# A recurrent gate over 1024 steps: the loop over bodies of 32 steps written out in full

**Profiler page.** The page is one execution under the profiler, slowest core; times in us unless marked ns, Lnnn a source line. Parts: engine busy times, 40 slices in busy tenths (PEclk is TensorE's granted clock), DMA queues, the critical chain, the costliest instruction groups (busy, mean ns, idle before and its releaser), DMA issues.

```text
span 2258.0 us, 162741 instructions
## 1 busy us (share of the span) xinstructions
PE 2064.0 (91%) x62504; PEld 1955.2 (87%) x62504; DVE 2058.4 (91%) x17923; ACT 1298.7 (58%) x8721; POOL 333.7 (15%) x785
## 2 busy tenths in 40 slices
PE   8999999999999999999999999999999999999987
PEld 8888888888888888888888888888888888888886
DVE  8999899999999999999999999999999999999988
ACT  5555555555555555555555555555555555555554
POOL 3111111111111111111111111111111111111110
PEclk9999999999999999999999999999999999999995
DMA  1000000000000000000000000000000000000000
GB/s 55 23 23 14 23 17 20 23 14 23 23 14 23 14 23 23 13 23 23 14 23 14 23 23 14 23 21 16 23 14 23 23 14 23 18 18 23 14 18 13
DMA packets 20724, 45.68 MB, mean 20 GB/s; under 512 B 2608, under 2 KB 2608, under 8 KB 20016
## 3 DMA queue, kind: packets, MB, share of 16 engines
q1 hardware_dynamic: 19584, 35.66, 4.7%
q10 hardware_dynamic: 432, 0.02, 0.0%
HBM read 18.89 MB, written 16.78 MB: 16 GB/s over the span
## 4 chain that ended last, share of the span: by engine, by line
DVE 46%; PE 39%; ACT 8%; issue 7%; DMA 0%; POOLq 0%; DVEq 0%
PE set_bank L339 38%; DVE aux_bank L534 20%; DVE aux_bank L524 15%; ACT aux_bank L409 8%; DVE aux_s L534 4%; DVE hist L471 4%; DVE hist L477 4%; PE in_bank L293 1%; PE set_bank L302 0%; DMA wz_whole<-wz_dram 0%; DVE wz_rest L454 0%; DVE wh_rest L454 0%; DVE zpart L500 0%; DVE wz_part L459 0%; DVE xpart L466 0%
## 5 line engine op out<-in xcount | busy, mean ns | idle before, releaser
L339 PE MATMUL set_bank<-hist,wh_part 128*128 128x24 bf16 x49152 | 1405.4, 173 | 173.4 <-DVE hist L477 163.7
L339 PEld LDWEIGHTS set_bank<-hist,wh_part 128*128 128x128 bf16 x49152 | 1306.6, 96 | 270.2 <-DVE hist L477 262.4
L409 ACT ACTIVATE aux_bank<-aux_bank 128x8 f32<-128x8 f32 x3072 | 497.8, 162 | 894.4 <-DVE aux_bank L524 894.3
L524 DVE TENSOR_REDUCE aux_bank<-set_bank 128x8 f32<-128x24 f32 x3072 | 588.7, 192 | 180.6 <-PE set_bank L339 147.9
L293 PE MATMUL in_bank<-xpart,wz_part 128*128 128x128 bf16 x9072 | 677.0, 218 | 0.0
L477 DVE TENSOR_TENSOR hist<-hist 128x8 f32<-128x8 f32 x4092 | 616.0, 162 | 0.0
L534 DVE TENSOR_TENSOR_SCAN aux_bank<-aux_bank,zu 128x16 f32<-128x16 f32 x3072 | 594.8, 194 | 1.7
L471 DVE TENSOR_TENSOR hist<-hist 128x8 f32<-128x8 f32 x4092 | 575.6, 161 | 0.0
L415 ACT ACTIVATE hist<-aux_bank 128x8 f32<-128x8 f32 x3072 | 539.3, 176 | 51.8
L293 PEld LDWEIGHTS in_bank<-xpart,wz_part 128*128 128x128 bf16 x9072 | 522.6, 96 | 0.0
L248 POOL TENSOR_TENSOR zpart<-zpart 128x128 f32<-128x128 f32 x504 | 201.8, 400 | 883.7 <-DVE zu L481 878.7
(11 more groups left out here) (31 smaller groups left out, 67.1 us busy)
## 6 DMA issues: line engine op xcount, KB each, us to landing
xpart<-x_dram SPq DMA_DIRECT2D x64, 256.0 KB, 2.7
y_dram<-ybuf SPq DMA_DIRECT2D x64, 256.0 KB, 2.2
wz_whole<-wz_dram SPq DMA_DIRECT2D x4, 256.0 KB, 4.7
wh_whole<-wh_dram SPq DMA_DIRECT2D x4, 256.0 KB, 5.9
alpha_s<-alpha_dram ACTq DMA_DIRECT2D x1, 2.0 KB, 4.0
hist<-h_dram ACTq DMA_DIRECT2D x1, 16.0 KB, 4.4
bias_s<-bias_dram ACTq DMA_DIRECT2D x1, 2.0 KB, 4.7
```

The source lines that it names most:

```text
L339: mm = pe.matmul(part_sets(j), w_block("h", w, j, k), upper(hist[:, before, :, cols(k)]), start=False, stop=(i == FINAL[j]), skip_group_ch ...
L409: nc.scalar.activation(gate_pairs(j)[:, 1::2], aux[j][:, SUM_AT:SUM_AT + B], ACT.Sigmoid)\
L524: dve.tensor_reduce(aux[j][:, SUM_AT:SUM_AT + B], part_sets(j).rearrange("p a c -> p c a"), AX.X, ALU.add).then_inc(pre_sum[j], 1)
```

**Timings so far.**

- time, median of 3 (lowest to highest): 2258.95 us (2256.0 to 2260.86)
- span of the profiled execution: 2258.0 us
- PE, PEld busy: 2064.0 us (91%), 1955.2 us (87%)
- DVE busy: 2058.4 us (91%)
- ACT, POOL busy: 1298.7 us (58%), 333.7 us (15%)
- chain that ended last, by engine: DVE 46%, PE 39%, ACT 8%, issue 7%
- instructions: 162741

**Reference program.**

```python
Wh = W[:, :D]
Wz = W[:, D:]
leak = 1.0 - alpha

def step(h, z_t):
    gate = jax.nn.sigmoid(h @ Wh.T + z_t @ Wz.T + b)
    h_new = jnp.tanh(h * leak + gate * z_t)
    return (h_new, h_new)
_, hs = jax.lax.scan(step, h_t, jnp.swapaxes(z, 0, 1))
...
x = x + _L0_cond_ref(cond_1024, x, L0_cond_W, L0_cond_b, L0_cond_alpha)
```

**Patch.** Every engine's loop is replaced by Python's own loop over all 32 bodies, so that each body is in the program by itself; the step numbers in the waits and in the DMA addresses become constants. The work of a body, its order and its waits stay.

```diff
         def x_steps(at):
 
-            return bass.ds(at * COLS, BLK * COLS)
+            return slice(at * COLS, (at + BLK) * COLS)
...
-        def bodies(engine_type, eng, emit):
-
-
-
-            with nc.Fori(0, BODIES - 1, engines=(engine_type,), hint_back_edge=True) as n:
-                emit(eng.snap(n * BODY), eng.snap(n * 16), False)
-            emit((BODIES - 1) * BODY, (BODIES - 1) * 16, True)
+        def bodies(emit):
+            for n in range(BODIES):
+                emit(n * BODY, n * 16, n == BODIES - 1)
...
-            bodies(mybir.EngineType.PE, pe, emit)
+            bodies(emit)
```

More of the change, by code:

```diff
@@ L198, in emit @@
                         .then_inc(stored_y[parity], 16)
-            bodies(mybir.EngineType.SP, sp, emit)
+            bodies(emit)
             for parity in range(2):
@@ L282, in emit @@
                         add_y(parity, q)
-            bodies(mybir.EngineType.Pool, pool, emit)
+            bodies(emit)
         @block.tensor
@@ L442, in emit @@
                         copy_z(1 - parity, q)
-            bodies(mybir.EngineType.Activation, act, emit)
+            bodies(emit)
         @block.vector
@@ L585, in emit @@
                         split_x(parity, [r], q)
-            bodies(mybir.EngineType.DVE, dve, emit)
+            bodies(emit)
 def kernel(x, cond_1024, L0_cond_W, L0_cond_b, L0_cond_alpha):
```

**Estimate beforehand.** The prediction took the ring through TensorE, VectorE and ScalarE as the bound, with TensorE's jump back adding to it: 2258.95 - 12.4 (edges) - 1 (opening-load stalls) = 2245.5 us, range 2236 to 2253.

**Effect.** New time over old: 0.9882, so faster.

| | before | after |
|---|---|---|
| time, median (lowest to highest) | 2257.64 us (2256.0 to 2260.86) | 2231.3 us (2231.01 to 2231.67) |
| span of the profiled execution | 2258.0 us | 2229.1 us |
| instructions in the profile | 162741 | 157400 |

The ratio is 0.9882, 95% interval 0.9869 to 0.9895: 26.3 us faster, about twice the 13.4 us of the forecast and outside its range.

The account below looks back on a forecast made before the run.

Parts of the forecast that it names:

- the jump lies on the ring: TensorE's jump back at each new body: about 0.55 us, 0.15 hidden, the excess of 0.40 us not won back.
- the ring: Steady step: TensorE's 48 recurrent products, VectorE's sums, ScalarE's sigmoid, VectorE's scan, ScalarE's tanh, VectorE's split, back to TensorE; 2.14 us.
- constants shorten no step: Waits in the steps: semaphore hops are already short, so constant waits were expected to give no shorter step.
- the longer program does not stall more: Strongest way to the other side: straight code stalls at fetches, two 0.4 us stalls per body, about 2271 us; slower 0.08.
- inside a body this keeps up: Instruction fetch in the loop: 8.39 MB by one queue, 52 bytes per instruction; bodies seem fetched anew, without delay inside them.
- the edge at 0.40 us: TensorE's idle time where a body begins is 0.56 us instead of 0.15; 31 such edges give 12.4 us.
- 31 x 0.40 + 1: Forecast saving: 30 repetitions and the way out at 0.40 us, plus 1 us from stalls ahead of TensorE's opening loads.
- one jump, one cost: At the body edges, the forecast counted only TensorE's jump, 0.40 us on the ring at each of 31 edges.

**Why the prediction was right in direction and half too small.**

**Main cause.** What the written-out program took away is stalls in the instruction streams of two engines, TensorE and VectorE. With both written out and the other three still in loops, the kernel took 2231.3 us, as with all five; with VectorE alone 2253.6 us, with TensorE alone 2257.21 us, against 2257.61 us. The stalls are of three kinds. Between the traces of before and after, the jumps back make up 18.5 us, a wait behind the way out of the loop 2.9 us, and stalls of VectorE inside every body 6.6 us; the two profiled executions differ by 28.9 us, the medians by 26.3. The forecast was 13.4 us less, 2245.5 us within 2236 to 2253.

**Right: the jump lies on the ring, and it goes.** The ring is the chain in which TensorE, VectorE and ScalarE hand each step on. The forecast was that the back edge of TensorE costs 0.40 us on it, is not won back, and vanishes. In the trace of before, 27 of the 30 edges of bodies 1 to 30 made the first step 0.3 to 0.5 us longer. In the trace after, the steps run through the edge at 2.14 us.

**Right: constants shorten no step.** The median step was 2.145 us and is 2.144 us, and with three engines left in loops with register waits the kernel took the same 2231.3 us.

**Right: the longer program does not stall more.** The forecast gave small weight to a written-out program that stalls more than the loop. Away from the edges it stalls less than the loop: 7.0 us are left in bodies 1 to 30, of 13.6.

**Wrong: "inside a body this keeps up".** This was the step that failed first. The forecast divided the 8.39 MB of the larger instruction queue by all instructions and took that as a sign that fetching inside a body costs nothing. But this queue says nothing of VectorE: it moved 512 packets before and with VectorE alone written out, and 496 once TensorE was. VectorE stalled for 0.20 us in step 26 of the 32 steps (counted from 0) in each of 31 repetitions, and less in steps 7 and 13. With these the steps of bodies 1 to 30 behind the first three lost 13.6 us, and 7.0 after: 6.6 us that the sum did not have. The row was there, in the view of waits of before: by "issue", 6.3 us in total, 31 times, in a loop of 31 repetitions.

```profile
DVE aux_bank L524 <- issue: 6.3, 31, 0.2
```

When VectorE's loop was put 64 instructions later by memsets ahead of it, the stalls came three steps earlier in the body, with their numbers in the program unchanged. And in the kernel after, all 26 stalls of VectorE of over 0.06 us by "issue" fall on a number, counted from 0 at the top of its program, that is 63 past a multiple of 128; one of them in the timeline of after:

```profile
1048.69 0.20 DVE L509 TENSOR_TENSOR_SCAN aux_bank<-aux_bank,zu 128x16 f32<-128x16 f32 x1 [0.24 <-issue]
```

**Wrong in size: the edge at 0.40 us.** The forecast had 31 x 0.40 + 1 = 13.4 us for edges and what follows them. The first three steps of bodies 1 to 30 held 19.1 us before and 0.6 after, and the way out of the loop, counted at 0.40 as one more edge, took 2.9 us; together 21.4 us less. Three edges took 1.1 to 1.2 us in their first step. These three and the way out stand in a row of the waits of before that the forecast did not use:

```profile
PE set_bank L339 <- issue: 6.4, 4, 2.5
```

VectorE stalls a second time inside step 0, on number 63 of its program, in 27 of the 31 rounds for over 0.15 us, and the two steps behind the edge lost 4.4 us, against 0.5 after. Behind the way out TensorE stood still in the middle of its products:

```profile
2185.21 0.37 PE L339 MATMUL set_bank<-hist,wh_part 128*128 128x24 bf16 x8 [2.51 <-issue]
```

The profile's records of the jump itself, of before, PEldq for TensorE and DVEq for VectorE (duration in ns: least, median, longest):

```profile
L169 PEldq COMPARE_BRANCH  x31: 88/357/1202, 89.8 to 2181.3; - x31
...
L169 DVEq COMPARE_BRANCH  x31: 61/68/90, 90.5 to 2182.0; - x31
```

The Trainium skill, "Advanced Engine Details and Errata", section Control Flow Timing, puts a compare-and-branch at about 108 ns. TensorE's median of 357 ns is over three times that, and VectorE's 68 ns is below it, but the record of the branch is not its whole cost: with TensorE on time, VectorE still came 0.28 us late out of its jump.

**Wrong: one jump, one cost.** The forecast counted TensorE's jump as if it alone held up the ring. VectorE jumps at nearly the same time, and its jump was hidden just behind TensorE's. With TensorE alone written out, VectorE's sums came 0.28 us late at each edge and its second stall added 0.14 us or more, so the kernel took 2257.21 us, 0.4 less than 2257.61 and no difference that can be told. The forecast's number would have been wrong by all of it for that smaller change; it came half right here only because all jumps went at once, which its reasoning did not ask for.

The Trainium skill, "Runtime: NRT & Kernel Launch", section Instruction fetch mechanics, says that instructions are fetched ahead in sequence, that a taken branch can force a wait for its target, and that crossing from one block to the next is mostly hidden. The traces agree on the second: the edges cost 19.1 us in the loop and 0.6 us in straight code. On the third they agree in part: in straight code 125 of VectorE's 151 crossings show no stall of over 0.06 us, but in the loop one crossing cost 0.20 us or more in every body. On the size of a block the measurement decides: the packets of the queue that goes with VectorE are of 8.2 KB, not the page's 16 KiB. On the first, no run here shows the order in which pieces are fetched.

**What to carry to other kernels.**

In a kernel whose engines hand on to each other in a ring, look for every engine's jump, not only for the one whose idle time is largest: here two jumps that lay side by side hid each other, and taking one away gave 0.4 us, taking both 26.3. Read a wait by "issue" whose count is that of the loop's rounds as a cost of the loop, even when it stands in the middle of the body, and multiply it out. Writing out the loops of TensorE and VectorE gave all of the gain here; those of GpSimd, SyncE and even ScalarE, which is on the ring as well, could stay.

**What was not expected of the hardware.**

VectorE's stalls of 0.08 to 0.26 us lie at places of its program that are multiples of 128 instructions apart, and stay there when the loop moves; whether one shows depends on which instruction of the step falls there. Where a loop lies in the program therefore counts: with 64 small memsets more in the prologue the kernel took 2270.88 us in one run, 13.3 us more than the 2257.61 us of the kernel before. And behind the way out of the loop TensorE stood still for 2.51 us, far more than at a jump back. VectorE's own wait there, 2.51 us with TensorE alone written out, is hidden behind TensorE's in the kernel before: with either one written out alone, the other still cost 2.6 to 2.9 us there.
